# Attention over 2048 tokens with three sets of query and key stacks, projections two heads ahead, and maxima as single 128-row matmuls

### Which function is being tuned?

```python
xn = _layernorm(x)                          # x: (1, 2048, 128)
Q = (xn @ Wq.T + bq).reshape(B, N, H, HD)   # H = 16, HD = 64
K = (xn @ Wk.T + bk).reshape(B, N, H, HD)
V = (xn @ Wv.T + bv).reshape(B, N, H, HD)
scores = jnp.einsum('bnhd,bmhd->bhnm', Q, K) * (SCALE * adaptive_scale)[None, :, None, None]
w = jax.nn.softmax(scores, axis=-1)
attn = jnp.einsum('bhnm,bmhd->bnhd', w, V).reshape(B, N, H * HD)
y = xn + (attn @ Wo.T + bo)                 # then a layer norm
...                                         # a mixture of experts, a gate, and the second layer
```

### What does the change do?

Units, jobs, projections and maxima get banks of their own: three for the scores, two for the contexts, two for maxima, one shared by jobs and projections. The stacks exist three times, and head h+2 is projected while head h runs, one projection every 16 steps; its moves go block by block. The maxima of head h+1 are 64 single matmuls over all 128 rows of the stacks, one a step, from step 8 of head h to step 7 of head h+1, each with a reduction of its own. GpSimd makes the low part of every unit. The lag is 4 units instead of 3, with 7 buffers instead of 5.

```diff
-LAG = 3
-PBUF = 5
+LAG = 4
+PBUF = 7
+SETS = 3
 OW = HD + 1
-S_BANKS = (0, 1)
-O_BANK = 2
-M_BANK = 4
-V_BANKS = (2, 3)
-PAIRS = NT * NB // 2
-ON_VECTOR = (3, 8, 13)
-PROJ_AT = {0: 0, 1: 1, 2: 2, 3: 3}
-LAST_W = 8
-ROWS_AT = {43: ("N", 0), 63: ("N", 1)}
-TOPS_AT = {41: 0, 62: 1}
-TURN = ({6: ("T", 3), 8: ("W", 3)},
-        {21: ("T", 0), 36: ("W", 0), 39: ("T", 1), 52: ("W", 1), 55: ("T", 2), 60: ("W", 2)})
-MAX_FROM, MAX_TO = 8, 62
-def max_pairs(k):
-    done = lambda j: (max(0, min(j, MAX_TO) - MAX_FROM) * PAIRS + MAX_TO - MAX_FROM - 1) // (MAX_TO - MAX_FROM)
-    return range(done(k), done(k + 1))
-def max_pair(p):
-    half, rest = divmod(p, PAIRS // 2)
-    mb, nt = divmod(rest, NT // 2)
-    return half * (NT // 2) + nt, 2 * mb
+S_BANKS = (0, 1, 2)
+O_BANK = 3
+M_BANK = 5
+W_BANK = 7
+V_BANKS = (0, 1, 2)
+PROJ_AT = {5 + 16 * n: n for n in range(NB)}
+FIRST_PROJ_AT = {n: n for n in range(NB)}
 VALUE_UNITS = NT * 2
-VALUES_AT = {NB + u * (STEPS - NB) // VALUE_UNITS: u for u in range(VALUE_UNITS)}
...
-def lower_on_vector(u):
-    return u % NT in ON_VECTOR
-def lower_count(u, on_vector):
-    return sum(lower_on_vector(e) == on_vector for e in range(u + 1))
+VALUES_AT = {k: [] for k in range(STEPS)}
+for _v in range(VALUE_UNITS):
+    VALUES_AT[4 + _v // 2 if _v < 8 else 8 + (_v - 8) * 2].append(_v)
+MAX_FROM = 8
+MAX_AT = {MAX_FROM + m: m for m in range(NT * NB)}
+CONTEXTS_AT = 6
+def maxima_at(h, k):
+    at = []
+    if k + STEPS in MAX_AT and 0 <= h < H:
+        at.append((h, MAX_AT[k + STEPS]))
+    if k in MAX_AT and h + 1 < H:
+        at.append((h + 1, MAX_AT[k]))
+    return at
+def projection_at(h, k):
+    if h == -1 and k in FIRST_PROJ_AT:
+        return 0, FIRST_PROJ_AT[k]
+    if k in PROJ_AT and h + 2 < H:
+        return h + 2, PROJ_AT[k]
 
 
 def jobs_of(h):
 
-    jobs = dict(ROWS_AT) if h < H - 1 else {}
-    if h >= 0 and not h == 0:
-        jobs |= TURN[h % 2] if h < H else TURN[0]
+    jobs = {}
+    if 0 <= h < H:
+        jobs[8] = ("N", h, 1)
+    if h + 1 < H:
+        jobs[40] = ("N", h + 1, 0)
+    if h % 2 and 0 < h < H:
+        for n in range(NB - 1):
+            jobs[16 * n + 25] = ("T", h // 2, n)
+            jobs[16 * n + 29] = ("W", h // 2, n)
+    if h % 2 == 0 and h > 0:
+        jobs[9] = ("T", h // 2 - 1, NB - 1)
+        jobs[13] = ("W", h // 2 - 1, NB - 1)
     return dict(sorted(jobs.items()))
...
-        two = lambda n, w, dt=F32: [sb(f"{n}{s}", w, dt) for s in range(2)]
-        q_stack, k_stack = two("q_stack", N, F16), two("k_stack", N, F16)
-        q_row, k_low = two("q_row", N, F16), two("k_low", N, F16)
-        q_upper = two("q_upper", N, F16)
...
-        zeros = sb("zeros", P, F16, NT)
+        some = lambda n, w, dt=F32, c=2: [sb(f"{n}{s}", w, dt) for s in range(c)]
+        q_stack, k_stack, q_row, k_low = (some(n, N, F16, SETS) for n in ("q_stack", "k_stack", "q_row", "k_low"))
...
-        QM = 32
-        unit_bank = lambda u: bank(S_BANKS[USE_OF["unit", u] % len(S_BANKS)])
-        job_bank = lambda j: bank(S_BANKS[USE_OF["job", j] % len(S_BANKS)])
-        def score_bank_free(eng, use):
...
-            if USE_OF[use] >= len(S_BANKS):
-                kind, n = SCORE_USES[USE_OF[use] - len(S_BANKS)]
-                eng.wait_ge(exp_done if kind == "unit" else job_done, n + 1)
...
+        unit_bank = lambda u: bank(S_BANKS[u % len(S_BANKS)])
+        job_bank = lambda j: bank(W_BANK)
+        proj_bank = lambda f, n: bank((M_BANK, M_BANK + 1, W_BANK, M_BANK)[n] if f == 0 else W_BANK)
...
+        def shared_bank_free(eng, use):
+            if USE_OF[use] >= 1:
+                kind, n = SHARED_USES[USE_OF[use] - 1]
+                eng.wait_ge(proj_done if kind == "projection" else job_done, n + 1)
...
+            def moves(f, n):
+                s, i = f % SETS, f * NB + n
+                sp.wait_ge(proj_done, i + 1)
+                move(blk(q_row[s], n)[0:HD, :], blk(k_stack[s], n)[HD:P, :], q_moved)
+                sp.wait_ge(split, i + 1)
+                move(blk(k_low[s], n)[0:HD, :], blk(q_stack[s], n)[0:HD, :], low_moved)
+                sp.wait_ge(q_moved, (i + 1) * QM)
+                ge(sp, k_doubled, i * 16)
+                move(blk(k_stack[s], n)[HD:P, :], blk(k_stack[s], n)[0:HD, :], k_doubled)
+                sp.wait_ge(low_moved, (i + 1) * 16)
+                ge(sp, high_moved, i * 16)
+                move(blk(q_stack[s], n)[0:HD, :], blk(q_row[s], n)[0:HD, :], high_moved)
+            def send_row(g, n):
+                sp.wait_ge(job_done, JOB["N", g, n] + 1)
+                move(q_row[g % SETS][HD:HD + 1, n * 2 * BLK:(n + 1) * 2 * BLK], row[:, n * P:(n + 1) * P], row_sent[n])
...
-                on_vector = lower_on_vector(u)
-                pe.wait_ge(low_vector if on_vector else low_pool, lower_count(u, on_vector))
+                pe.wait_ge(low_done, u + 1)
...
-            def maximum(g, p):
-                s = g % 2
-                nt, mb = max_pair(p)
-                if p < 2:
-                    pe.wait_ge(proj_done, g * NB + 2 * (p + 1))
-                if mb == 0 and nt % TPB == 0:
-                    pe.wait_ge(q_moved[nt // TPB], (g + 1) * QM)
-                if nt == 0:
-                    for b in (mb, mb + 1):
-                        pe.wait_ge(k_doubled[b], g * 16 + 16)
-                ge(pe, max_taken, g * PAIRS + p - 1)
-                at = M_BANK + 2 * (p % 2)
-                q = slice(nt * P, (nt + 1) * P)
-                pe.matmul(bank(at), q_row[s][0:HD, q], blk(k_stack[s], mb)[0:HD, :], start=True, stop=True)
-                pe.matmul(bank(at + 1), q_upper[s][HD:P, q], blk(k_stack[s], mb + 1)[HD:P, :], start=True,
+            def maximum(g, m):
+                s = g % SETS
+                nt, mb = divmod(m, NB)
+                if m == 0:
+                    pe.wait_ge(k_doubled, (g + 1) * NB * 16)
+                    pe.wait_ge(high_moved, (g + 1) * NB * 16)
+                ge(pe, max_taken, g * NT * NB + m - 1)
+                if g == 0 and m < 2:
+                    pe.wait_ge(proj_done, NB)
+                pe.matmul(bank(M_BANK + m % 2), q_stack[s][:, nt * P:(nt + 1) * P], blk(k_stack[s], mb), start=True,
                           stop=True).then_inc(max_mm, 1)
...
-                    if main:
-                        scores(h, k)
-                    if (h, k) in JOB:
-                        job(h, k)
-                    if prep and k in PROJ_AT:
-                        projection(h + 1, PROJ_AT[k])
-                    if not main and k in VALUES_AT:
-                        unit_of_values(VALUES_AT[k])
-                    if prep:
-                        for p in max_pairs(k):
-                            maximum(h + 1, p)
-                    u = h * STEPS + k - LAG
-                    if u >= 0:
-                        pv(u)
+                    if h >= 0:
+                        scores(h * STEPS + k)
+                    if (h, k) in JOB_AT:
+                        job(JOB_AT[h, k])
+                    if projection_at(h, k):
+                        projection(*projection_at(h, k))
+                    if h < 0:
+                        for v in VALUES_AT[k]:
+                            unit_of_values(v)
+                    for g, m in maxima_at(h, k):
+                        maximum(g, m)
+                    if h * STEPS + k >= LAG:
+                        pv(h * STEPS + k - LAG)
...
-            def projection(g, n):
-                s = g % 2
-                at = bank(M_BANK + n)
-                act.wait_ge(proj_ready, g * NB + n + 1)
-                act.wait_ge(head_step, g * HEAD_STEPS + COLS_SET)
-                ge(act, split, g * NB + n - 1)
-                act.activation(kq32[n % 2][:, :], at, ACT.Identity, bias=kq_cols[s][:, 1:2], scale=kq_cols[s][:, 0:1])
-                act.activation(blk(k_stack[s], n), at, ACT.Identity, bias=kq_cols[s][:, 1:2],
-                               scale=kq_cols[s][:, 0:1]).then_inc(proj_done, 1)
+            def whole(f, n):
+                act.wait_ge(proj_ready, f * NB + n + 1)
+                act.wait_ge(head_step, f * HEAD_STEPS + COLS_SET)
+                ge(act, split, f * NB + n - 1)
+                act.activation(kq32[n % 2][:, :], proj_bank(f, n), ACT.Identity, bias=kq_cols[f % 2][:, 1:2],
+                               scale=kq_cols[f % 2][:, 0:1])
+            def high(f, n):
+                act.activation(blk(k_stack[f % SETS], n), proj_bank(f, n), ACT.Identity, bias=kq_cols[f % 2][:, 1:2],
+                               scale=kq_cols[f % 2][:, 0:1]).then_inc(proj_done, 1)
...
+                    if h >= 0:
                         act.wait_ge(scored, u + 1)
                         ge(act, pv_done, u + 1 - PBUF)
                         act.activation(blk(prob, u % PBUF), unit_bank(u), ACT.Exp).then_inc(exp_done, 1)
-                    if (h, k) in JOB:
-                        job(h, k)
-                    if prep and k in PROJ_AT:
```

(230 more changed lines are left out.)

28 lines of the change are left out of this document (9 added, 19 removed).

### What did one profiled run look like?

One profiled execution on the slowest core, in us unless ns is written; L12 is line 12 of the kernel. 1 busy time (PEld: TensorE's weight loads), 2 busy tenths in 40 slices (PEclk: granted clock), 3 DMA queues, 4 the chain that ended last, 5 costly groups with the idle time before them and its releaser, 6 DMA issues. The chain is left out here.

```text
span 1878.9 us, 44305 instructions
## 1 busy us (share of the span) xinstructions
PE 1684.3 (90%) x17733; PEld 996.8 (53%) x17733; DVE 1318.7 (70%) x1800; ACT 1085.4 (58%) x1888; POOL 1207.4 (64%) x1063
## 2 busy tenths in 40 slices
PE   4798894999999999999999999999999998498998
PEld 2576661345555555555555555555555555255886
DVE  5598886776767768667676676776867753653777
ACT  2487774755556555655556655555565566275554
POOL 2255553677767767767776776866776787023996
PEclk8699997999999999999999999999999999689999
DMA  1111101011010010100101101011010100002221
GB/s 58 58 57 67 45 23 44 4 28 31 2 33 13 21 33 2 32 15 20 31 2 32 26 7 33 2 31 28 7 31 2 31 2 20 17 1 79 77 84 54
DMA packets 42074, 55.68 MB, mean 30 GB/s; under 512 B 10106, under 2 KB 34818, under 8 KB 39683
## 3 DMA queue, kind: packets, MB, share of 16 engines
q1 hardware_dynamic: 41876, 52.93, 10.1%
HBM read 30.61 MB, written 1.19 MB: 17 GB/s over the span
## 5 line engine op out<-in xcount | busy, mean ns | idle before, releaser
L721 POOL TENSOR_TENSOR prob_low<-prob 128x512 f16<-128x512 f32 x832 | 889.5, 1091 | 327.6 <-ACT prob L945 323.6
L945 ACT ACTIVATE prob<-ps 128x512 f32<-128x512 f32 x1024 | 611.9, 600 | 507.2 <-PE ps L860 506.9
L1030 DVE TENSOR_REDUCE maxima<-ps 128x2 f32<-128x1024 f32 x512 | 625.3, 1223 | 238.6 <-PE ps L888 233.6
L808 PE MATMUL ps<-values,prob 128*128 128x65 f16 x4096 | 492.0, 195 | 22.1 <-DVE prob_low L721 20.2
L808 PEld LDWEIGHTS ps<-values,prob 128*128 128x128 bf16 x4096 | 382.0, 98 | 214.6 <-issue 60.3
L810 PE MATMUL ps<-values,prob 128*128 128x64 f16 x4096 | 487.7, 196 | 0.0
L811 PE MATMUL ps<-values,prob_low 128*128 128x65 f16 x4096 | 484.4, 193 | 0.0
L859 PE MATMUL ps<-q_stack,k_stack 128*128 128x512 f16 x1024 | 392.3, 383 | 39.5 <-ACT prob L945 19.3
L810 PEld LDWEIGHTS ps<-values,prob 128*128 128x128 bf16 x4096 | 387.5, 98 | 59.7 <-issue 5.0
L860 PE MATMUL ps<-q_row,k_low 65*128 65x512 f16 x1024 | 394.6, 385 | 0.0
L811 PEld LDWEIGHTS ps<-values,prob_low 128*128 128x128 f16 x4096 | 387.4, 100 | 0.0
(11 more groups left out here) (241 smaller groups left out, 2294.5 us busy)
## 6 DMA issues: line engine op xcount, KB each, us to landing
f_weight<-combine SPq DMA_DIRECT2D x17, 1024.0 KB, 4.7
f_w_raw<-in_f_w SPq DMA_DIRECT2D x16, 256.0 KB, 2.7
q_row<-k_stack SPq DMA_DIRECT2D x64, 64.0 KB, 2.0
q_upper<-k_stack SPq DMA_DIRECT2D x64, 64.0 KB, 2.0
k_stack<-k_stack SPq DMA_DIRECT2D x64, 64.0 KB, 2.0
k_low<-q_stack SPq DMA_DIRECT2D x16, 256.0 KB, 3.1
q_stack<-q_row SPq DMA_DIRECT2D x16, 256.0 KB, 3.0
f_w_raw<-in_f_w SPq DMA_DIRECT2D x27, 128.0 KB, 2.1
```

Source lines behind the costliest of these rows:

```text
L721: eng.tensor_tensor(blk(prob_low, u % PBUF), blk(prob, u % PBUF), blk(prob_high, u % PBUF), ALU.subtract).then_inc(done, 1)
L808: pe.matmul(o, buf(prob_high, j), v[:, 0:OW], start=(mt == 0 and j == 0), stop=False, skip_group_check=True)
L945: act.activation(blk(prob, u % PBUF), unit_bank(u), ACT.Exp).then_inc(exp_done, 1)
L1030: dve.reduce_max(maxima[:, nt * NB + mb:nt * NB + mb + 2], ps[:, at:at + 2, :], AX_X).then_inc(max_taken, 1)
```

### How long did it take before?

| what | before |
|---|---|
| median of 3 runs | 1876.28 us (1875.26 to 1878.9) |
| profiled execution, its own time | 1880.79 us |
| its span | 1878.9 us |
| granted TensorE clock, mean | 0.956 |
| PE busy | 1684.3 us (90%) |
| VectorE (DVE) busy | 1318.7 us (70%) |
| GpSimd (POOL) busy | 1207.4 us (64%) |
| ScalarE (ACT) busy | 1085.4 us (58%) |
| first and last score matmul of the attention | 368.7 and 1585.5 us |

### What was expected?

TensorE was taken to set the pace in heads 0 to 14: -60.5 idle - 23 clock + 9 work + 12 waits = -62.5 us; with +8 in the last head, net -54.5, about 1821 us, between 1797 and 1850 in 8 cases of 10.

### Did it help?

New time over old: 0.9856, so faster.

| what | after |
|---|---|
| median of 4 runs | 1848.88 us (1848.46 to 1851.66) |
| ratio to the kernel before | 0.9856, 95% interval 0.9839 to 0.9873 (before: 1875.78 us, 4 runs) |
| profiled execution, its own time | 1849.05 us |
| its span | 1847.2 us |
| granted TensorE clock, mean | 0.960 |

The kernel is 26.9 us faster by the medians, just under half of the 54.5 us that were forecast, and 1.1 us inside the upper end of the stated range (1850 us). (The traced execution of the kernel before took 1880.79 us, 5 us more than its median, so the spans differ by 31.7 us.)

What follows compares the result with a forecast made beforehand.

Steps and rivals of the forecast that it cites:

- TensorE sets the pace, and the work of a unit hardly changes: Heads 0 to 14: TensorE busy 1098.0 of 1158.5 us; work per head goes from 65.3 to 65.9 us.
- 9 us more: TensorE's work over 15 heads, each unit carrying one maximum matmul at 0.81 + 0.22 us.
- The 2% of clock comes back, 23 us: Heads 0 to 14: most of the missing 2% of granted TensorE clock returns, counted as -23 us.
- Giving all low parts to GpSimd is only a cost, +8 us in the last head: All splits on GpSimd need at least 68 us a head, limiting only the last head: +8 us.
- I leave 0.8 us of waits a head (12 us): Heads 0 to 14: of TensorE's 60.5 us idle time, all goes except 12 us of waits left.
- The row of four projections is what stalled the kernel before and halved its clock: At each head's start, four projections hold up ScalarE's exponentials; the clock is then 0.50 for some 5 us.
- A third score bank takes waits away: Heads 0 to 14: with spread projections, jobs' own bank and more lag, it removes most idle and clock loss; no separate size.
- GpSimd paces the last head, +8 us: Last head: GpSimd's splits are the limit, about 71 us against 63 us from 1527 to the end.
- The preparation nearly cancels: Before head 0: the extra projections and the later maxima should nearly cancel, so no term in the sum.
- The way to slower, an exposed weight load of the single maximum: Each maximum costs 0.42 instead of 0.22 us: 192 us more, ending near 2010 us; slower given 0.05.
- -62.5 for the heads: Heads 0 to 14: -60.5 idle, -23 clock, +9 work, +12 waits left.

### Why the gain came, and why it was half of the forecast

**The main cause of the measured gain** (1875.8 to 1848.9 us, ratio 0.9856, interval 0.9839 to 0.9873) is that GpSimd makes the low part of every unit. Done alone on the kernel before, it took the time to 1834.2 us, 40.4 us less; put back alone on the kernel after, with 3 units in 16 on VectorE again, it took the time to 1874.9 us, the whole gain. The move took away TensorE's waits for VectorE's low parts (20.2 us in heads 0 to 14) and the half clock behind them. The rest of the change as it stands costs 14.7 us, 1848.9 against 1834.2 us. It costs that because TensorE waits at the N jobs, the transposes of the row maxima, for VectorE's reduction to them (the tops): with these jobs three steps later, and nothing else changed, the kernel took 1808.4 us, which is 25.8 us less than with the low parts alone moved. The lag of 4 with 7 buffers, the three sets of stacks and the single maxima were not undone alone, so the share of each is not shown.

Point by point:

- **TensorE sets the pace, and the work of a unit hardly changes** (0.81 us and 0.22 us for a maximum): right. A unit took 1.02 us. TensorE's busy time in heads 0 to 14 is 1063.9 us after the change, and 1074.1 us in the kernel before with the low parts moved, whose clock is the same: 10 us less where the forecast had 9 us more. Some 10 of these 19 us are rounding, as 960 units were counted at 0.81 + 0.22 = 1.03 us and take 1.02; the rest was not traced. By the Trainium skill, page "TensorE: Matmul & The Clock Gate", section "Wait — 56ns, not 53.3ns?", back-to-back matmuls of 512 columns start 215.7 ns apart at the full clock; this trace agrees, 0.22 us from 874.41 to 874.63 us.
- **The 2% of clock comes back, 23 us**: right in kind, smaller in size. The clock rose from 0.98 to 1.00, but these are rounded: summed over stretches of 1 us, heads 0 to 14 lost 18.7 us to the half clock before and 2.8 us after, so 15.9 us came back. The forecast had it fall at the start of each head; it fell in 8 of the 15.
- **Giving all low parts to GpSimd is only a cost, +8 us in the last head**: this step failed too, by its sign. It is the part that made the gain, 40.4 us when done alone; the forecast credited the lost time to the spread projections, the banks and the lag, and gave VectorE's low parts no share in the waits.
- **"I leave 0.8 us of waits a head (12 us)"**: this step failed, and it is the largest miss of the sum. TensorE idled 48.2 us in heads 0 to 14, 3.2 us a head: 35.2 us at 30 N jobs, 1.2 us each, and 13.2 us once a head at the maxima, where VectorE prepares weights. The forecast took the waits of the kernel before away and did not ask what new ones the schedule made. The N job stood one step behind the last maximum that it needs, and three steps behind a projection whose split VectorE takes ahead of that maximum. With the N jobs three steps later the 35.2 us went and the kernel with them, by 40.5 us.
- **The row of four projections is what stalled the kernel before and halved its clock**: half right. With the low parts moved to GpSimd and the row left, 20.5 us of waits for the exponentials stayed; the half clock came with VectorE's low parts. In the kernel before, VectorE made the fourth unit's low part behind four splits that wait for ScalarE; in head 7 TensorE idled 0.85 us on an exponential and 1.08 us on the low part within 2 us, and ran at half rate behind them. With the low parts on GpSimd and the row left as it was, the clock is 1.00 and falls in head 0 only. With the row spread and 3 low parts in 16 back on VectorE, it fell at the start of heads 2, 4, 6, 8, 10 and 12. Put in a row again in the kernel after, the projections cost only 8.9 us, since 22.7 us of waits for the tops and 13.0 us for the maxima went away as 36.8 us at the projections came; with the N jobs out of the way the row costs 29.5 us (1837.8 against 1808.4 us). So spreading them is worth as much as that, once the tops are no longer waited for. In these two kernels the projections share one bank; before they had four, so this is not the price that they had there.
- **A third score bank takes waits away**: it does not. With two the kernel took 1849.4 us, 0.5 us more.
- **GpSimd paces the last head, +8 us**: right in kind (it is busy for 62.6 of the 63.0 us). Head 15 grew from 58.9 to 63.0 us, and what lies behind it from 293.0 to 295.2 us.
- **The preparation nearly cancels**: wrong by 8.4 us. From 310 us to the first unit it took 66.9 instead of 58.5 us. In the trace after the change TensorE waits 1.66 us for the moves of all four blocks before the first maximum and three times 1.4 us for VectorE behind a projection of head 1, and at the end ten reductions in a row hold up the matmuls of the maxima; the clock falls to half there, at 372 us. No run took these away.
- **The way to slower, an exposed weight load of the single maximum**: did not happen; the load hid, as the 0.22 us shows.

The sum by the traces: preparation +8.4, heads -46.4 (idle -12.3, busy -34.1), head 15 +4.1, rest +2.2, together -31.7 us, of which about 5 us are the traced execution of the kernel before being slower than its median. Forecast were -62.5 for the heads, +8 for head 15, 0 for the preparation. In the heads the idle time was forecast to fall by 48.5 us and fell by 12.3; the busy time was forecast to fall by 14 us and fell by 34.1. That the second miss made up for over half of the first is luck.

### What carries over to other kernels?

Before crediting a new schedule with the idle time of the old one, walk each hand-over of the new one: what stands in the producer's queue ahead of the piece that the pacing engine asks for next, and how many steps lie between. Here three more steps of distance for a tiny transpose were worth 40.5 us, more than the 26.9 us of the change itself. And when a change has many parts, try its cheapest one alone on the old kernel: one line gave 40.4 of the 67 us that lie between 1875 and 1808 us. An undo that costs little may hide two large opposite waits; read them in the trace before calling the part worthless.

### What was not expected of the hardware?

- VectorE and GpSimd slow each other where both subtract in SBUF: the low part takes 678 ns on VectorE alone and 1431 ns (median of 30) beside GpSimd's, which itself goes from 1.04 to as much as 1.33 us after the change and 1.59 us before. The Trainium skill says as much in "GPSIMD Engine Reference", section "Specifications": the SBUF interfaces are shared, with contention for Vector instructions of two SBUF inputs. These traces agree. VectorE's maxima, read from the matmul banks, keep their 0.69 us.
- So an engine that takes half as long again for the same operation (1.04 against 0.68 us) was still the right one for all of it, as it had nothing else in its queue.
- TensorE's clock fell to half behind two gaps of 0.85 and 1.08 us within 2 us in the kernel before, and stayed at 1.00 in the kernel after, where single gaps of 1.2 us come twice a head. With 3 low parts in 16 put back on VectorE it fell behind a single gap of 2.03 us (until 530.67 us), but not behind the same gap one head later (until 606.95 us). What tells the two apart was not traced.
